# A graph network's third layer: edge attribute products of two chunks at once, with a block-diagonal weight

### What does this kernel compute?

```python
def _L2_gnn_ref(H, Xe, id_Xe, M_W, M_b, U_W, U_b):
    features = H[id_Xe[0]]                           # gather by source: (200000, 64)
    M_in = jnp.concatenate([features, Xe], axis=1)   # Xe: edge attributes, 64 wide
    Y = jax.nn.relu(M_in @ M_W.T + M_b)
    Z = jax.ops.segment_sum(Y, id_Xe[1], num_segments=H.shape[0])
    U_in = jnp.concatenate([H, Z], axis=1)
    return jax.nn.relu(U_in @ U_W.T + U_b)
```

### What was edited?

Two chunks' attributes are stacked on the 128 partitions, and the weight stands twice on the diagonal of a 128 x 128 tile that is zero elsewhere. One product of 128 x 128 by 128 x 128 then gives both chunks' results side by side in `pb`. The host lays the attributes out anew (`ea64`), so that a group's tile is 128 x 512 instead of 64 x 1024.

```diff
-        wbs = st.sb("wbs", [D, D])
+        wbs = st.sb("wbs", [2 * D, 2 * D])
...
-        ea = [st.sb(f"ea{s}", [D, G * P]) for s in range(RB)]
+        ea = [st.sb(f"ea{s}", [2 * D, G // 2 * P]) for s in range(RB)]
...
-                sp.dma_start(wbs[:, :], wb).then_inc(s_c, 16)
-                sp.wait_ge(s_c, 32)
+                sp.wait_ge(s_one, 1)
+                for k in range(2):
+                    sp.dma_start(wbs[k * D:(k + 1) * D, k * D:(k + 1) * D], wb).then_inc(s_c, 16)
+                sp.wait_ge(s_c, 48)
...
+                nc.vector.memset(wbs[:, :], 0.0).then_inc(s_one, 1)
...
-                        sp.dma_start(ea[q][:, :], g.d["ea64T"][:, bass.ds(c0 * P, G * P)]).then_inc(s_ea[q], 16)
+                        sp.dma_start(ea[q][:, :], g.d["ea64"][:, bass.ds(u * (R * G // 2 * P) + s * (G // 2 * P), G // 2 * P)])\
+                            .then_inc(s_ea[q], 16)
...
-                        for j in range(G):
-                            mm = nc.tensor.matmul(pb[s][:, j, :], ea[h * R + s][:, j * P:(j + 1) * P], wbs[:, :],
-                                                  start=True, stop=True)
+                        for j in range(G // 2):
+                            mm = nc.tensor.matmul(pb[s][:, 2 * j:2 * j + 2, :], ea[h * R + s][:, j * P:(j + 1) * P],
+                                                  wbs[:, :], start=True, stop=True)
...
+    a["ea64"] = a.pop("ea64T").reshape(64, NCH // 2, 2, P).transpose(2, 0, 1, 3).reshape(128, EP // 2)
```

### What did one profiled run look like?

One profiled execution on the slowest core, in us unless ns is written; L12 is line 12 of the kernel. 1 busy time (PEld: TensorE's weight loads), 2 busy tenths in 40 slices (PEclk: granted clock), 3 DMA queues, 4 the chain that ended last, 5 costly groups with the idle time before them and its releaser, 6 DMA issues. The chain is left out here.

```text
span 7960.7 us, 115324 instructions
## 1 busy us (share of the span) xinstructions
PE 5289.7 (66%) x35178; PEld 4388.4 (55%) x35178; DVE 3006.3 (38%) x3810; ACT 1808.0 (23%) x3844; POOL 3740.0 (47%) x3427
## 2 busy tenths in 40 slices
PE   0437666676666677677269985766766667665498
PEld 0414444444444444445169984666666666655498
DVE  3845555565555555556452221111111111111421
ACT  0013333343333333334000001222221222221000
POOL 2756545556445546456300005666666666665100
PEclk9567777777777777777579995555555555555698
DMA  8133334343343433333269965555555555553496
GB/s 308 31 96 107 104 106 114 106 120 106 102 112 106 113 110 107 110 110 109 49 227 365 364 234 151 171 168 166 174 167 168 168 168 174 166 156 113 175 391 248
DMA packets 666786, 1262.12 MB, mean 159 GB/s; under 512 B 175658, under 2 KB 475243, under 8 KB 640917
## 3 DMA queue, kind: packets, MB, share of 16 engines
q1 hardware_dynamic: 388724, 726.96, 26.8%
q10 hardware_dynamic: 168480, 416.21, 15.5%
q0 software_dynamic: 109184, 115.05, 7.2%
HBM read 924.66 MB, written 490.51 MB: 178 GB/s over the span
## 5 line engine op out<-in xcount | busy, mean ns | idle before, releaser
L658 POOL DMA_INDIRECT att_gl<-tab_l,att_ix x1568 | 1818.3, 1160 | 1464.9 <-DVE att_msg L810 983.8
L1145 POOL DMA_INDIRECT sum_gl<-tab_l,sum_ixs x1568 | 1551.3, 989 | 962.5 <-issue 482.1
L899 ACT ACTIVATE att_acc<-att_pc 128x392 bf16<-128x392 f32 x2352 | 1094.0, 496 | 1866.7 <-remote 722.4
L677 PE MATMUL att_pc<-att_acc,att_ohv 128*128 128x392 bf16 x2352 | 927.9, 395 | 635.7 <-ACT att_acc L899 322.8
L674 PE MATMUL att_pc<-att_ohl,att_ohv 128*128 128x392 bf16 x2352 | 936.5, 398 | 143.8 <-DVE att_ohl L773 143.7
L1065 DVE TENSOR_TENSOR sum_t<-sum_pb,sum_gl 128x512 f32<-128x512 f32 x196 | 135.2, 690 | 2132.8 <-remote 1658.1
L677 PEld LDWEIGHTS att_pc<-att_acc,att_ohv 128*128 128x128 bf16 x2352 | 253.7, 108 | 1075.3 <-ACT att_acc L899 592.7
L1095 PE MATMUL sum_pm<-sum_msg,sum_S 128*128 128x64 f32 x3136 | 683.4, 418 | 245.4 <-ACT sum_msg L1119 242.5
L1095 PEld LDWEIGHTS sum_pm<-sum_msg,sum_S 128*128 128x128 f32 x3136 | 665.1, 327 | 268.5 <-ACT sum_msg L1119 228.1
L715 PE MATMUL att_pm<-att_msg,att_S 128*128 128x69 f32 x3136 | 597.5, 348 | 250.0 <-issue 198.6
L693 PEld LDWEIGHTS att_pl<-att_xe,att_S 128*128 128x128 f32 x3136 | 662.5, 235 | 173.6 <-issue 149.7
(11 more groups left out here) (349 smaller groups left out, 5256.8 us busy)
## 6 DMA issues: line engine op xcount, KB each, us to landing
A<-att_acc SPq DMA_DIRECT2D x2352, 98.0 KB
l_a<-A SPq DMA_DIRECT2D x147, 1568.0 KB, 8.8
l_at<-AT SPq DMA_DIRECT2D x98, 1568.0 KB
att_dall<-in_dst ACTq DMA_DIRECT2D x224, 448.0 KB
sum_dall<-in_dst SPq DMA_DIRECT2D x196, 512.0 KB
sum_a<-A SPq DMA_DIRECT2D x49, 1568.0 KB
AT<-sum_at ACTq DMA_DIRECT2D x49, 1568.0 KB
tot<-att_o ACTq DMA_DIRECT2D x56, 1022.0 KB
```

The source lines that it names most:

```text
L658: nc.gpsimd.indirect_dma_start(out=gl[s][:, c, :], out_offset=None, in_=g.tab_l, in_offset=bass.IndirectOffsetOnAxis(ap=ix[s][:, c:c + 1], ...
L677: nc.tensor.matmul(pc[c][m % 2][:, 0:LO], ohv[c][h][:, m, :, 1], acc[c][(t * CJ + m - 1) % CR][:, :], start=False, stop=True).then_inc(s_m ...
L899: nc.scalar.activation(acc[c][n % CR][:, :], pc[c][m % 2][:, 0:LO], ACT.Copy).then_inc(s_acc[c], 1)
L1145: nc.gpsimd.indirect_dma_start(out=gl[q][:, j, :], out_offset=None, in_=g.tab_l, in_offset=bass.IndirectOffsetOnAxis(ap=ixs[q][:, j:j + 1] ...
```

### How long did it take before?

| quantity | value |
|---|---|
| median of three runs | 7891.02 us (7853.38 to 7937.3) |
| profiled execution, its own time | 7962.61 us |
| its span in the trace | 7960.7 us |
| TensorE matmul busy, whole span | 5289.7 us, 66% |
| GpSimd busy, whole span | 3740.0 us, 47% |
| VectorE busy, whole span | 3006.3 us, 38% |
| granted TensorE clock, mean | 0.685 of full speed |
| in the edge loop, 5800 to 6200 us: granted clock | 0.50 |
| the same 400 us: TensorE matmul, GpSimd busy | 275.54 us, 248.71 us |
| the same 400 us: DMA share, rate | 0.53, 170 GB/s |

### Faster or slower?

New time over old: 1.0334, so slower.

The changed kernel took 8199.82 us (median of ten runs, 8119.99 to 8274.55) against 7959.69 us for the kernel before on the same chips (7853.38 to 7995.19): a ratio of 1.0334, 95% interval 1.0269 to 1.0398. The ratio compares fast runs alone, without those over 1.5% above the fastest of their kernel; the two medians by themselves give 1.030. The changed kernel is slower by some 240 us. The three runs shown ahead of the prediction are the three lowest of the kernel before's ten. The profiled execution has a span of 8177.6 us.

The account below looks back on a forecast made before the run. The prediction took GpSimd's wait for the addition, behind TensorE's attribute product, to cap the gain at 450 us. Of 347 us saved on TensorE it counted two thirds, 230 us: 7891 - 230 = 7660 us, range 7500 to 7860.

Parts of the forecast that it names:

- The product's cost: Third layer's edge loop, TensorE: 16 records of about 0.222 us replace 32, 3.5 us a step instead of 7.09, 347 us less.
- The rival named in the prediction: Attribute product: streaming fp32 columns sets the pace, 8 us a step, adds 90 us, 7980 us; slower by over 1%: 0.07.
- What the waiting engines waited for: VectorE's and ScalarE's remote waits, 548.8 and 269.1 us in 800 us: some probably transfers, which would absorb part of the gain.
- GpSimd's wait for the addition: Edge loop: GpSimd waits 143.3 of 800 us for VectorE's addition after the product; caps the gain at 450 us.

### Why was the prediction wrong?

The forecast was 7660 us and the changed kernel took 8199.82 us, on the other side of the kernel before.

- **The product's cost: right.** The step said that 16 records of 0.222 us would replace 32, since twice the streaming still hides behind a weight load, and put the saving at 347 us on TensorE. The trace shows 348 us (697 to 349 us of product records in all), a little of it from the clock: 16 records took 3.73 us at a granted clock of 0.50 and 3.25 us where it rose. The rival named in the prediction, that streaming sets the pace and the product gets dearer (8 us a step), did not come about; the kernel became slower on another path.
- **What the waiting engines waited for: wrong.** The prediction took some of the waits that the trace calls remote for transfers that would absorb part of the gain. Those that were traced were TensorE's own signals: the semaphore that a matmul raises to tell others that it is done. They came on time while GpSimd had issued gathers for less than 7.5 us without a break, and over 1 us late in 99 to 100% of the cases after 12.5 us, by 7.8 us on average before and 10.0 us after. With the changed kernel's gathers cut into bursts of eight, no recorded signal was late; with seven of eight gathers left out, none either.
- **GpSimd's wait for the addition: wrong in sign, and this is the step that failed.** The prediction took it that a quicker product shortens this wait, and counted two thirds of 347 us. The wait grew from 427.8 to 667.5 us, and with it GpSimd's idle time before gathers from 962.5 to 1203.3 us, which accounts for the loss. Bursts (gathers less than 0.9 us apart) take 1991 us in both kernels, so the loop is as long as these bursts and the breaks between them, and the breaks went from 478 to 703 us. That a quicker engine could change how GpSimd's bursts fall was not considered.

The main cause, then: with the quicker product GpSimd's bursts of gathers ran together. Bursts of 31 or 32 gathers, none before, came 21 times; TensorE's signals fell behind in them, and after each GpSimd stood idle for 17.1 us on average, 360 us in all, until evictions, relu, sums, products and addition had been caught up. Issuing each stacked product twice, which adds nothing but TensorE work, brought the kernel from 8199.82 back to 7941.39 us, ratio 0.9981 to the kernel before, with no burst of 31 or 32; so it is the speed of the product, and not the layout or the loads, that costs. Cutting the bursts at eight brought 8026.29 us with the change and 8040.65 us without it, so with short bursts the change costs nothing. Without most gathers the same change made the kernel 465.5 us faster (7278.99 to 6813.47 us).

How the bursts come to join was read from the traces and not tried by itself. Before, GpSimd often stood still after eight gathers (41 breaks of 4.8 us); after, it did so 4 times. That the two additions of a step come close together, and so free two groups' gathers at once, is not the difference: they came under 2 us apart in 37 of 98 steps before, in 53 after, and in 62 with each stacked product issued twice. But additions 4 to 13 us apart came in 2, 28 and 2 steps, and 17 of the 21 bursts of 31 or 32 hold such a pair. In them late signals of the next step come one by one within the burst, and each lets an addition go that frees eight more gathers. Why the quicker product leads to this spacing isn't shown. Nor has any run long bursts with signals on time, so what the late signals cost by themselves stays unseparated from the length of the bursts.

Open: what in the chip holds the signals. The traces show that it begins some 8 to 12 us into a burst, that what is still held at the burst's end comes out a median of 2.6 us after the last gather, and that by the records the work itself is done by then. Whether it is the descriptors, the gathers' own signals (16 each) or their small writes wasn't tried.

### What carries over to other kernels?

An engine made faster can make a loop slower where it was the brake that kept another engine's bursts short: before counting a gain, see what its signal sets free, and look at the bursts that follow. A wait that the profile calls remote on a program for one core is worth tracing to the semaphore before it is put down to a transfer; here it was signals raised 8 to 10 us on average after their work, and the forecast of 3% faster, which had left them out, met a result of 3% slower. Where TensorE has to answer quickly, GpSimd's gathers can be kept in short bursts with room to land between them, but weigh what that costs: here, at 13.0 us a group, it took away the loss and left both kernels slower than the kernel before (8026.29 and 8040.65 us against 7959.69 us). No run made the quicker product pay with all gathers in place.

### What did the runs show of the hardware?

- While GpSimd issued indirect gathers (128 rows of 256 bytes, most of them 1.25 us apart) without a break, TensorE's semaphore updates were over 1 us late in 0% of the cases in the first 7.5 us, in 24% and 65% (before and after) from 7.5 to 12.5 us, and in 99 to 100% behind that. Held ones came out as little as 0.06 us apart when the gathers stopped.
- An fp32 product with 64 contracted rows and 64 streamed columns and one with 128 and 128 cost nearly the same: 32 records took 7.09 us and 16 took 3.73 us, 0.22 and 0.23 us each at a granted clock of 0.50. The weight loads' median is 330 ns with 64 rows and 333 ns with 128. The Trainium skill, "TensorE: Matmul & The Clock Gate", section "LDWEIGHTS (loading the stationary operand)", says that a load's time goes by its columns and not by the contracted rows; the trace agrees.
- From 5800 to 6200 us the granted clock stood at 0.50, the 1.2 GHz level, before the change, and went between 1.2 and 2.4 GHz after it (mean 0.59). In the changed kernel it was 0.50 while TensorE ran sums and products without a break from 5986.3 to 5994 us, 1.00 from 5996 to 6002 us, through the transposes and 5 us of waiting behind them, and 0.50 again from 6004 us. Less TensorE work did not lower it: without most gathers its mean was 0.50 before the change and 0.70 after.
